# One graph layer with residual and layer norm on 8 cores: group 1's two halves placed on both sides of group 0's own part, and another last root

**Trace summary.** The page is one execution under the profiler, slowest core; times in us unless marked ns, Lnnn a source line. Parts: engine busy times, 40 slices in busy tenths (PEclk is TensorE's granted clock), DMA queues, the critical chain, the costliest instruction groups (busy, mean ns, idle before and its releaser), DMA issues.

```text
span 130.6 us, 1323 instructions; the slowest of 8 cores (127.7 to 130.6 us)
## 1 busy us (share of the span) xinstructions
PE 101.8 (78%) x464; PEld 81.0 (62%) x464; DVE 88.6 (68%) x84; ACT 75.8 (58%) x70; POOL 8.4 (6%) x26
## 2 busy tenths in 40 slices
PE   0009499857394899999999876965999999999960
PEld 0007277544172688878886654643788877999960
DVE  0026286548270897895797796854899878899962
ACT  4133755174605748765766746455858756967841
POOL 3000000000000000000000000000000000038720
PEclk9999959999967779999999999999999999999997
DMA  3998999999999999999999999999999999997031
GB/s 58 166 322 329 336 333 310 327 342 308 336 327 344 333 324 342 330 353 296 353 339 344 316 347 313 327 324 320 348 327 348 333 324 330 360 292 253 30 120 40
DMA packets 8357, 38.87 MB, mean 298 GB/s; under 512 B 928, under 2 KB 1824, under 8 KB 5664
## 3 DMA queue, kind: packets, MB, share of 16 engines
q1 hardware_dynamic: 8352, 38.80, 91.0%
HBM read 38.27 MB, written 0.52 MB: 297 GB/s over the span
## 4 chain that ended last, share of the span: by engine, by line
PE 50%; DMA 32%; ACT 8%; SPq 4%; DVE 3%; issue 1%; ACTq 0%; DVEq 0%
PE acc L560 36%; DMA raw<-adj 32%; PE tail L560 10%; ACT head L406 8%; SPq L295 4%; DVE rest L504 2%; PE rows L611 1%; PE rows_first L594 1%; PE rows L598 0%; PE rows_first L602 0%; PE rows_low L595 0%; ACT normed L417 0%; DVE centered L523 0%; DVE stats L452 0%; PE rows L602 0%
## 5 line engine op out<-in xcount | busy, mean ns | idle before, releaser
L504 DVE TENSOR_TENSOR rest<-raw,head 128x2304 fp32r<-128x2304 f32 (+4 forms) x52 | 78.8, 1541 | 31.9 <-ACT head L406 28.6
L406 ACT CAST head<-raw 128x2304 fp32r<-128x2304 f32 (+4 forms) x52 | 66.6, 1305 | 44.6 <-DMA raw<-adj 25.4
L560 PE MATMUL acc<-head 128*128 128x512 f32 x72 | 20.8, 411 | 13.2 <-ACT head L406 13.2
L560 PEld LDWEIGHTS acc<-head 128*128 128x128 f32 x72 | 12.8, 190 | 19.8 <-ACT head L406 17.7
L560 PE MATMUL acc<-head,rest 128*128 128x512 f32 x72 | 24.0, 417 | 0.0
L560 PE MATMUL acc<-rest,head 128*128 128x512 f32 x72 | 23.8, 414 | 0.0
L560 PEld LDWEIGHTS acc<-rest,head 128*128 128x128 f32 x72 | 14.7, 204 | 3.3
L560 PEld LDWEIGHTS acc<-head,rest 128*128 128x128 f32 x72 | 14.4, 200 | 3.3
L560 PE MATMUL acc<-head,own_head 128*128 128x512 f32 x16 | 7.1, 533 | 11.3 <-ACT head L406 11.3
L560 PEld LDWEIGHTS acc<-head,own_head 128*128 128x128 f32 x16 | 3.5, 243 | 13.0 <-issue 9.5
L560 PE MATMUL tail<-head,late_head 128*128 128x256 f32 x36 | 9.6, 288 | 0.0
(11 more groups left out here) (65 smaller groups left out, 61.1 us busy)
## 6 DMA issues: line engine op xcount, KB each, us to landing
raw<-adj SPq DMA_DIRECT2D x18, 1152.0 KB, 17.1
raw<-adj SPq DMA_DIRECT2D x19, 512.0 KB, 18.0
raw<-adj SPq DMA_DIRECT2D x3, 1024.0 KB, 13.4
raw<-x_late SPq DMA_DIRECT2D x2, 512.0 KB, 17.1
raw<-adj SPq DMA_DIRECT2D x3, 256.0 KB, 18.0
own<-x_own SPq DMA_DIRECT2D x2, 256.0 KB, 8.3
residual<-h SPq DMA_DIRECT2D x1, 384.0 KB, 22.7
last_x<-x_late SPq DMA_DIRECT2D x1, 256.0 KB, 16.7
```

Of the source, the lines that this page charges most:

```text
L406: nc.scalar.copy(head_of(step), raw_part(step)).then_inc(head_ready, 1)
L504: nc.vector.tensor_tensor(rest_of(step), raw_part(step), head_of(step).bitcast(fp32), ALU.subtract).then_inc(rest_ready, 1)
L560: last = nc.tensor.matmul(bank, x_part(i, first + j), ring[:, at + cols.start:at + cols.stop], start=opens, stop=closes and ends)
```

**Old kernel.**

| | before |
|---|---|
| median of 3 runs (lowest to highest) | 132.34 us (131.96 to 133.51) |
| the profiled execution's own time | 132.39 us |
| its span (slowest core; all cores) | 130.6 us (127.7 to 130.6) |
| TensorE, VectorE, ScalarE busy | 78%, 68%, 58% of the span |
| HBM read | 38.27 MB |
| the queue's packets, share of 16 engines' span | 91.0% |

**Task.**

```
y = 0.9 * (adj @ x) + 0.1 * h            # adj 8192x8192, x and h 8192x128, fp32
z = x + y
out = (z - mean(z)) / sqrt(var(z) + 1e-5)   # over the 128 features of a row
```

**Change tried.** Behind the joint part come group 1's first half, then group 0's own part, then the second half. Each of the three sums has one bank from the first piece to the last, so a joint block's columns of group 1 go to two banks in two matmuls of 256 columns, where one of 512 was before. Group 1's first half needs no addition of two partial sums any more; the copies to SBUF of the first two sums are ScalarE's, and the last is made in one VectorE instruction from the bank and h. The order of the three units of normalisation follows: group 1's first half, group 0, group 1's second half. The last two chunks get their inverse root by another series of operations, in which ScalarE has a part and the chunks are treated apart.

```diff
@@ pieces
 PIECES += pieces_of((0, 1), OWN, WITH_X, 0, C)
 X_TO = len(PIECES)
+LOW = X_TO
+PIECES += pieces_of((1,), LATE_FROM, LOW_HALF, 0, PART)
+FIRST_OWN = len(PIECES)
 PIECES += pieces_of((0,), LATE_FROM, FIRST, 0, C)
-LOW = len(PIECES)
-PIECES += pieces_of((1,), LATE_FROM, LOW_HALF, 0, PART)
 HIGH = len(PIECES)
 PIECES += pieces_of((1,), LATE_FROM, HIGH_HALF, PART, C)
-LAST_OF = [LOW - 1, X_TO - 1]
-OPENS_HALF = [LOW, HIGH]
-END_OF_HALF = [HIGH - 1, len(PIECES) - 1]
+CLOSES = [FIRST_OWN - 1, HIGH - 1, len(PIECES) - 1]
-LATE_BEFORE = {19: 0, 24: 1, 28: 2}
+LATE_BEFORE = {19: 0, 23: 1, 27: 2}
-COPY_AT = [LOW + 3, X_TO + 3]
-VAR_AT = [LOW + 7, HIGH + 4]
-LAST_T_AT = HIGH + 2
-TURN_AT = [LOW + 5, HIGH + 3]
-UNITS = [(0, 0, C), (1, 0, PART), (1, PART, C)]
+COPY_AT = [FIRST_OWN + 2, HIGH + 3]
+VAR_AT = [FIRST_OWN + 5, HIGH + 4]
+TURN_AT = [FIRST_OWN + 3, HIGH + 3]
+UNITS = [(1, 0, PART), (0, 0, C), (1, PART, C)]
@@ block.scalar
+            def copy_acc(u):
+                g, low, high = UNITS[u]
+                act.wait_ge(piece_used, CLOSES[u] + 1)
+                nc.scalar.copy(y_t[:, g, low * P:high * P], acc[u][:, 0:(high - low) * P]).then_inc(y_t_ready[u], 1)
...
             normalise(0)
             normalise(1)
+            make_half_std(PART)
             act.wait_ge(minus_mean_ready, 1)
-            nc.scalar.activation(centered[:, 0:F], rows_of(1, PART), ACT.Identity,
+            nc.scalar.activation(centered[:, :], rows_of(1, PART), ACT.Identity,
                                  bias=minus_mean[:, :]).then_inc(centered_by_act, 1)
-            make_half_std(2)
+            act.wait_ge(inverse_ready[0], 1)
+            nc.scalar.activation(inverse_square[:, :], inverse[:, 1, PART:PART + 1], ACT.Copy,
+                                 scale=inverse[:, 1, PART:PART + 1]).then_inc(inverse_square_ready, 1)
+            make_half_std(PART + 1)
+            act.wait_ge(factor_ready[0], 1)
+            nc.scalar.activation(rstd[:, 1, PART:PART + 1], inverse[:, 1, PART:PART + 1], ACT.Copy,
+                                 scale=factor[:, 0:1]).then_inc(rstd_ready[2], 1)
@@ block.vector
-            add_h()
-            make_second_last_t()
+            make_last_y_t()
             dve.wait_ge(chunk_ready[0], 1)
             make_stats(1, PART)
-            make_var(1, PART).then_inc(var_ready[2], 1)
+            make_var(2, PART).then_inc(var_ready[2], 1)
             dve.wait_ge(var_ready[2], 1)
             nc.vector.tensor_scalar(minus_mean[:, :], mean_var[:, 1, PART, 0:1], -1.0, None,
                                     ALU.mult).then_inc(minus_mean_ready, 1)
+            make_weighted_var(PART)
+            make_inverse(PART)
             dve.wait_ge(chunk_ready[1], 1)
             make_stats(1, PART + 1)
-            make_var(1, PART + 1).then_inc(var_ready[2], 1)
-            dve.wait_ge(var_ready[2], 2)
-            nc.vector.tensor_scalar(centered[:, F:2 * F], rows_of(1, PART + 1), mean_var[:, 1, PART + 1, 0:1], None,
-                                    ALU.subtract).then_inc(centered_by_dve, 1)
-            make_rstd(2)
-            nc.vector.tensor_scalar(normed[:, 1, (PART + 1) * F:C * F], centered[:, F:2 * F], rstd[:, 1, C - 1:C], None,
-                                    ALU.mult).then_inc(normed_by_dve, 1)
+            make_var(2, PART + 1).then_inc(var_ready[2], 1)
+            make_weighted_var(PART + 1)
+            dve.wait_ge(weighted_ready, 1)
+            dve.wait_ge(inverse_square_ready, 1)
+            nc.vector.tensor_scalar(factor[:, 0:1], inverse_square[:, :], weighted_var[:, 0:1], 0.75,
+                                    ALU.mult, ALU.add).then_inc(factor_ready[0], 1)
+            make_inverse(PART + 1)
+            dve.wait_ge(weighted_ready, 2)
+            dve.wait_ge(inverse_ready[1], 1)
+            nc.vector.scalar_tensor_tensor(out=factor[:, 1:2], in0=inverse[:, 1, C - 1:C],
+                                           scalar=weighted_var[:, 1:2], in1=inverse[:, 1, C - 1:C],
+                                           op0=ALU.mult, op1=ALU.mult).then_inc(factor_ready[1], 1)
+            dve.wait_ge(factor_ready[1], 1)
+            nc.vector.scalar_tensor_tensor(out=rstd[:, 1, C - 1:C], in0=factor[:, 1:2], scalar=0.75,
+                                           in1=inverse[:, 1, C - 1:C], op0=ALU.add,
+                                           op1=ALU.mult).then_inc(last_rstd_ready, 1)
+            dve.wait_ge(last_rstd_ready, 1)
+            nc.vector.tensor_scalar(normed[:, 1, (PART + 1) * F:C * F], rows_of(1, C - 1), mean_var[:, 1, C - 1, 0:1],
+                                    rstd[:, 1, C - 1:C], ALU.subtract, ALU.mult).then_inc(normed_by_dve, 1)
@@ block.tensor
-                if i < LOW:
-                    return [(acc[g][:, :], slice(n * W, (n + 1) * W), i == LAST_OF[g]) for n, g in enumerate(gs)]
-                return [(tail[i >= HIGH][:, 0:HALF], slice(0, HALF), i in END_OF_HALF)]
+                if i < X_TO:
+                    return [(acc[1][:, :], slice(0, W)), (acc[0][:, 0:HALF], slice(W, W + HALF)),
+                            (acc[2][:, 0:HALF], slice(W + HALF, 2 * W))]
+                if FIRST_OWN <= i < HIGH:
+                    return [(acc[1][:, :], slice(0, W))]
+                return [(acc[0 if i < FIRST_OWN else 2][:, 0:HALF], slice(0, HALF))]
```

More of the change, by code:

```diff
@@ L137 @@
 RESIDUAL_AT, LAY_AT = 9, 11
-COPY_AT = [LOW + 3, X_TO + 3]
-VAR_AT = [LOW + 7, HIGH + 4]
-LAST_T_AT = HIGH + 2
-TURN_AT = [LOW + 5, HIGH + 3]
-UNITS = [(0, 0, C), (1, 0, PART), (1, PART, C)]
+COPY_AT = [FIRST_OWN + 2, HIGH + 3]
+VAR_AT = [FIRST_OWN + 5, HIGH + 4]
+TURN_AT = [FIRST_OWN + 3, HIGH + 3]
+UNITS = [(1, 0, PART), (0, 0, C), (1, PART, C)]
+STATS_BEFORE = [0, PART, PART + C]
 VARS = [1, 1, PART]
@@ L176, in build @@
         y_t = sbuf("y_t", [P, G, W])
-        with_h_t = sbuf("with_h_t", [P, HALF])
-        last_t = sbuf("last_t", [P, W])
-        centered = sbuf("centered", [P, PART * F])
+        centered = sbuf("centered", [P, F])
         normed = sbuf("normed", [P, G, C * F])
@@ L188, in build @@
         inverse = sbuf("inverse", [P, G, C])
-        ratio = sbuf("ratio", [P, G, C])
         minus_half = sbuf("minus_half", [P, C])
@@ L196, in build @@
         minus_means = sbuf("minus_means", [P, G, C])
-        std = sbuf("std", [P, G, C])
+        weighted_var = sbuf("weighted_var", [P, PART])
+        inverse_square = sbuf("inverse_square", [P, 1])
+        factor = sbuf("factor", [P, PART])
         rstd = sbuf("rstd", [P, G, C])
-        acc = [psum(f"acc_{g}") for g in range(G)]
-        tail = [psum(f"tail_{part}") for part in range(2)]
+        acc = [psum("acc_low"), psum("acc_first"), psum("acc_high")]
         rows = [psum("rows_first"), psum("rows_low")]
@@ L212, in build @@
         residual_ready = sem("residual_ready")
-        y_t_ready = [sem(f"y_t_ready_{g}") for g in range(G)]
-        with_h_t_ready = sem("with_h_t_ready")
-        last_t_ready = sem("last_t_ready")
+        y_t_ready = [sem(f"y_t_ready_{u}") for u in range(len(UNITS))]
         rows_ready = [sem(f"rows_ready_{u}") for u in range(2)]
@@ L221, in build @@
         half_std_ready = sem("half_std_ready")
-        std_steps = sem("std_steps")
+        weighted_ready = sem("weighted_ready")
+        inverse_ready = [sem(f"inverse_ready_{c}") for c in range(PART, C)]
+        inverse_square_ready = sem("inverse_square_ready")
+        factor_ready = [sem(f"factor_ready_{c}") for c in range(PART, C)]
         root_steps = sem("root_steps")
         minus_half_ready = sem("minus_half_ready")
+        last_rstd_ready = sem("last_rstd_ready")
         rstd_ready = [sem(f"rstd_ready_{u}") for u in range(len(UNITS))]
@@ L227, in build @@
         centered_by_act = sem("centered_by_act")
-        centered_by_dve = sem("centered_by_dve")
         normed_by_act = [sem(f"normed_by_act_{u}") for u in range(len(UNITS))]
@@ L371, in _, with make_half_std @@
         def _(act):
[L372 to L381, removed]
+            def copy_acc(u):
+                g, low, high = UNITS[u]
+                act.wait_ge(piece_used, CLOSES[u] + 1)
+                nc.scalar.copy(y_t[:, g, low * P:high * P], acc[u][:, 0:(high - low) * P]).then_inc(y_t_ready[u], 1)
+            def make_half_std(c):
+                act.wait_ge(var_ready[2], c - PART + 1)
+                nc.scalar.activation(half_std[:, 1, c:c + 1], mean_var[:, 1, c, 1:2], ACT.Sqrt,
                                      scale=0.25, bias=eps_quarter[:, :]).then_inc(half_std_ready, 1)
@@ L397, in _ @@
                 if what == "adj":
-                    for g in range(G):
-                        if i == COPY_AT[g]:
-                            copy_acc(g)
+                    for u in range(2):
+                        if i == COPY_AT[u]:
+                            copy_acc(u)
                 act.wait_ge(landed[load_of(step)], 16)
@@ L408, in _ @@
             normalise(1)
+            make_half_std(PART)
```

(74 more changed lines are left out.)

**Estimate beforehand.** The stream of pieces sets the end, with group 0's normalisation moving onto the path: the last normalisation ends near 130.6 us instead of 128.46, and 132.34 plus 2.1 gives 134.4 us, 8 times in 10 between 132.9 and 135.8.

**Outcome.** Change in run time: +1.2%.

| | before | after |
|---|---|---|
| median (lowest to highest), us | 132.49 (131.82 to 133.51), 6 runs | 133.91 (133.76 to 134.44), 6 runs |
| ratio, 95% interval | | 1.0117 (1.0074 to 1.0159) |
| the profiled execution's own time, us | 132.39 | 133.99 |
| its span, slowest core (all cores), us | 130.6 (127.7 to 130.6) | 131.9 (130.1 to 131.9) |
| TensorE, VectorE, ScalarE busy | 78%, 68%, 58% | 80%, 67%, 58% |

The kernel became 1.2% slower. It is not one disturbed core: in the profiled executions the spans of seven cores are longer and one is 0.5 us shorter, and the mean of the 8 went from 129.18 to 130.81 us. The granted TensorE clock does not explain it either, since in the mean of the cores and executions it was 0.96 of full speed for both kernels.

The account below looks back on a forecast made before the run.

Parts of the forecast that it names:

- the wait: Last unit: its first half_std comes only behind ScalarE's four group 0 normalisations, about 128.4 us; VectorE waits before last chunk's statistics.
- The stream: Last pieces: ScalarE's copy and VectorE's longer statistics push the last rests back some 0.7 us, off the path.
- The sum of the prediction: Kernel end: last normalisation ends near 130.6 us instead of 128.46; the 2.1 us are added to 132.34.
- The turn of group 0: Behind a copy, where group 1's first half was turned up to 120.45 us, with two turns more: until 120.7.
- the end of its statistics: VectorE's statistics of group 0, among the last pieces, end near 122.1 us.
- The term that was too large: GpSimd from group 0's statistics to the shift: 4.86 us in the kernel before; now expected to end near 126.9.
- 2.2 us to the end: Behind ScalarE's four normalisations: half_std, inverse, statistics, variance, half_std, inverse, factor, rstd and normalisation take about 2.2 us.
- The shorter root: Last unit's new inverse root: worth about 0.3 us by itself, already included in the sum.
- The joint part: Joint blocks issue more matmuls, but TensorE waits for pieces there and should absorb them; no size given.

**Why the prediction was right, and which of its terms were off.**

**The main cause.** The change makes the kernel slower because group 0's four chunks, and no longer two chunks of group 1, are the last to be finished beside the end of the stream. That costs in two places. The first is a wait: ScalarE takes its work in the order of its program and holds at group 0's normalisation until GpSimd's root is there (2.76 us idle); the new last root wants a half_std (a square root of the variance) from ScalarE behind that, ahead of the last chunk's statistics (VectorE 0.84 us idle). With the wait taken away alone, the mean span of the cores fell from 130.91 to 130.11 us, half of the 1.63 us that the change had added to 129.28. The second is work among the last pieces: without group 0's statistics as well it fell to 129.73. With the order put back and all else of the change kept, it was 129.46 us and the median 132.50, against 132.48 for the kernel before. So of the 1.63 us some 0.80 belong to the wait and 0.38 to the statistics; 0.27 more went with the order, for which ScalarE's later copy is a candidate that no run took away alone, and 0.18 stay with the rest of the change. Each of these differences has a standard error of 0.11 to 0.14 us.

**The wait costs only with the order and the new root together.** The prediction placed the wait at the first half_std of the last unit, in front of the last chunk's statistics. The trace shows exactly this: half_std starts when the fourth normalisation ends (127.31 us, overlapping its last stretch) and the statistics start at 127.72. With the order changed alone, under the old root, ScalarE sat idle for 2.89 us on the same GpSimd result and the last two chunks, from the third chunk's statistics to the end, took 3.16 us, about as in the kernel before (3.13 us); under the new root and the old order they took 3.02; under both, 3.68. These 0.66 us, 3.68 less 3.02, are lost only in the pair. The spans agree: the order alone added 0.88 us (on another chip), everything but the order 0.18, and both together 1.63, which is 0.57 more than the sum.

**The stream.** The prediction said that ScalarE's copy and the longer statistics push the last subtractions back by 0.7 us, off the path. The last subtraction ended at 124.49 us on the slowest core, where it had ended at 123.73, so the size was right, and in the changed kernel this is off the chain that ended last, as said. But it is not free: it is the next limit, and with the wait taken away 0.83 us of the loss stayed. The sum of the prediction has no term for it, and needed none as long as the wait came last. In the mean of the cores of the profiled executions TensorE began the plain fp32 blocks 1.06 us later (122.70 to 123.76). ScalarE's last cast accounts for 0.53 of these (120.77 to 121.30), and the way from there to the blocks for the rest (1.93 to 2.46 us). The way was still 2.38 us with the wait alone taken away and fell back to 2.02 when the statistics were left out. That the 0.53 us are ScalarE's copy, which takes 0.58, is argued and not shown: no run moved the copy alone, and the kernel without the wait, whose work up to there is the same, ended its last cast at 121.06 us.

**The terms of the sum.** The prediction added 2.1 us, and the medians moved by 1.4. The turn of group 0 (forecast until 120.7 us, measured 120.70) and the end of its statistics (122.1, measured 122.05) were right on the slowest core. That they agree to the tenth is in part luck, since over the 8 cores the start of the plain fp32 blocks spreads from 121.24 to 124.12 us in the kernel before and from 123.05 to 124.84 in the changed one. The term that was too large is GpSimd: 4.86 us from the end of the statistics to the shift had been taken over from the kernel before, and it was 3.83 (122.05 to 125.88). The same stretch took 3.83 or 3.84 us on all 8 cores of the changed kernel and 4.82 to 5.08 us on those of the kernel before. Of the kernel before, GpSimd's timeline shows why:

```profile
118.61 0.52 POOL L333 TENSOR_TENSOR error<-square,var_eps 128x4 f32<-128x4 f32 x1
119.38 0.73 POOL L339 TENSOR_SCALAR minus_means<-mean_var 128x4 f32<-128x4 f32 x1
120.20 0.48 POOL L343 TENSOR_TENSOR rstd<-root,correction 128x4 f32<-128x4 f32 x1
```

and of the changed kernel, the same three:

```profile
124.64 0.20 POOL L331 TENSOR_TENSOR error<-square,var_eps 128x4 f32<-128x4 f32 x1
125.08 0.24 POOL L337 TENSOR_SCALAR minus_means<-mean_var 128x4 f32<-128x4 f32 x1
125.41 0.20 POOL L341 TENSOR_TENSOR rstd<-root,correction 128x4 f32<-128x4 f32 x1
```

The instructions are the same, over 128x4 numbers; 1.73 us for the three have become 0.64. In the kernel before VectorE was subtracting pieces beside them for most of the time, here it had ended its last subtraction at 124.49 us. The root itself (128x4), which falls among subtractions in both kernels, took 1.32 us in both. The duration of a GpSimd chain was taken from a crowded stretch and set into a stretch where its last five instructions have no subtraction beside them. On the slowest core the forecast put the end at 130.6 us and it came at 129.72; the 1.0 us of this term is more than the whole difference. Behind ScalarE's normalisations the prediction gave 2.2 us to the end, and it was 2.30 (127.42 to 129.72).

**The shorter root** was put at 0.3 us by itself. It measured 0.1 us: from the last chunk's statistics to the end 2.13 us became 2.03 with the order put back. The new series has one operation fewer behind the inverse (three steps of 0.2 us became two), but its factor starts 0.28 us after the start of the inverse and takes 0.22, where the old ratio started 0.21 us after it and took 0.16.

**The joint part.** The prediction let TensorE's slack take in the extra matmuls. That step missed by a small amount: with group 1's joint matmuls cut on the kernel before, the mean span rose from 129.28 to 129.73 us (ratio 1.0070, 1.0026 to 1.0115), and with both groups' cut it rose by 0.49 us on another chip (1.0048, 1.0020 to 1.0077). On the slowest core of the kernel before TensorE was busy for 66.77 of the 80 us from 10 to 90, so there is slack; from 100 to 120 us it was busy throughout. What exactly carries the half microsecond to the end stays open, since it did not grow with the number of cuts. In the changed kernel it may be offset in part: with the order put back, the cuts, the new root and the single last sum together cost 0.18 us (ratio 1.0036, 0.9996 to 1.0075).

**What to carry to other kernels.**

Look first at making what comes last beside the end of a stream the smallest unit of closing work: its copy, its statistics and its normalisation stand among the last pieces in each engine's program, and here four chunks in that place instead of two cost 0.88 us by themselves. Before an engine is given a part in the last chain, look at what stands ahead of it in its program and what that waits for: here a wait of 2.89 us cost nothing under one root, and one of 2.76 us cost 0.66 us under another, which asked that engine for one small result earlier.
A duration taken from a trace belongs to its surroundings: here the same GpSimd chain took 4.86 us beside VectorE's subtractions and 3.83 us where they had ended ahead of its last five instructions.

**What the hardware showed.**

GpSimd's small instructions stretch while VectorE subtracts. In the changed kernel the root of group 1's first half falls among subtractions of 1,024 columns:

```profile
113.54 5.11 DVE L489 TENSOR_TENSOR rest<-raw,head 128x1024 fp32r<-128x1024 f32 x5 [0.55 <-ACT head L404]
113.66 1.16 POOL L327 TENSOR_TENSOR square<-root 128x2 f32<-128x2 f32 x1
114.90 1.11 POOL L331 TENSOR_TENSOR error<-square,var_eps 128x2 f32<-128x2 f32 x1
116.10 1.21 POOL L335 TENSOR_SCALAR correction<-error 128x2 f32<-128x2 f32 x1
```

One subtraction of that size takes 1.22 us, and the three GpSimd instructions, on 128x2 numbers, take 1.16, 1.11 and 1.21 us each. At the end of the same kernel (on 128x4) error and correction, with no subtraction beside them, took 0.20 us each. The pattern is in the ends: square, error, correction, rstd and shift of this root each began during a subtraction and ended 0.05 to 0.06 us behind it (the shift at 118.71, the subtraction at 118.65), while minus_means began at 117.28 in the gap between two subtractions and took 0.24 us. The square at the end of the kernel took 0.36 us: it began 0.29 us before the last subtraction ended and outlasted it by 0.06. So what a small GpSimd instruction cost depended on how much of a subtraction was left when it began.

The Trainium skill, "SBUF — State Buffer", section "Who interferes with whom", says that a VectorE instruction with two SBUF inputs contends with a GpSimd instruction that reads SBUF, and calls the port pair that the two share an exclusive lock. By that rule, the trace agrees: the subtraction reads two tiles of SBUF, and the GpSimd instructions end just behind it. No run here took the subtractions away alone, so the rule is borne out by these rows and not tested.
